# A four-layer graph network on one core: tanh halves combined on VectorE before the column sum on TensorE

### What does this kernel compute?

```python
node_proj = h @ Wf + bf                     # 1536 x 256
img_proj = img_feats @ Wi + bi              # 36 x 256
logits = (jnp.tanh(node_proj[:, None, :] + img_proj_n) @ Wa)[..., 0] + ba[0]
att = jax.nn.softmax(logits, axis=1)
img = jnp.einsum('nr,nrd->nd', att, img_n)
h1 = h @ Wn + bn
neigh = jax.ops.segment_sum(h1[src], dst, num_segments=N)
msg = neigh + img @ Wim + bim
out = jax.nn.relu(jnp.concatenate([msg, h1], axis=1) @ Wap + bap)
```

### Which lines change?

- A lot is now one group of regions with both channel halves: 27 lots. ScalarE writes the upper half to `upper` (one buffer) and the lower half to one of two `lower` buffers. VectorE multiplies the upper half by its Wa column in place, then multiplies the lower by its Wa column and adds the upper. TensorE sums over the partitions with a padded column of ones.
- The lots stand elsewhere in TensorE's order: one every second tile of the h1 loop from tile 4, then two in each tile of the aggregation (after its source tiles 5 and 11).
- The products of the image features with Wi and Wim take the features as weights (36 rows out) and the matrix as the moving operand; the results are copied out and transposed.
- The text projection is done by thirds, two of them ahead of the image product, in six banks.
- The small loads go into the loop over the basis chunks, the bias bn into `vt` early, and the store of the first adjacency behind the load of Wim.

```diff
-        tanh = part(adj_flat[2], 0, [2, 4, 512])
-        LOTS = 3 * 9 * 2
+        LOTS = 3 * 9
+        upper = part(adj_flat[2], 0, [4, 512])
+        lower = [[part(adj_flat[2], 8192, [4, 512])], [part(hflat, H1 + 12288, [3, 512]), part(adj_flat[2], 16384, [1, 512])]]
...
 # SyncE, in the loop over the basis chunks
+                if n == FIRST_SMALL:
+                    sp.wait_ge(c_ready, 8)
+                if FIRST_SMALL <= n < FIRST_SMALL + N_SMALL:
+                    to, of = small[n - FIRST_SMALL]
+                    sp.dma_start(to, of, allow_slow_non_contiguous=True).then_inc(weights["small"], 16)
...
-            sp.dma_start(as_dram, adj_flat[0]).then_inc(weights["as_out"], 16)
...
+            sp.wait_ge(weights["wim"], 16)
+            sp.dma_start(as_dram, adj_flat[0]).then_inc(weights["as_out"], 16)
...
 # VectorE
+            def halves(count):
+
+                for _ in range(count):
+                    n = n_halves[0]
+                    if n == LOTS:
+                        return
+                    n_halves[0] += 1
+                    dve.wait_ge(upper_ready, n + 1)
+                    dve.tensor_scalar(upper, upper, wa[:, 0:1], None, ALU.mult).then_inc(upper_scaled, 1)
+                    dve.wait_ge(upper_scaled, n + 1)
+                    dve.wait_ge(lower_ready, n + 1)
+                    g = 0
+                    for v in lower[n % 2]:
+                        groups = v.shape[1]
+                        x = dve.scalar_tensor_tensor(v, v, wa[:, 1:2], upper[:, g:g + groups, :], ALU.mult, ALU.add)
+                        g += groups
+                    x.then_inc(halves_ready, 1)
...
+                if i >= 2 and i % 2 == 0:
+                    halves(1)
...
                     dve.scalar_tensor_tensor(ua[:, i % 2, :], psum[:, i % 2, :], scl[:, 1:2], kit["bb"][:, 1, :], ALU.mult, ALU.add).then_inc(acc_read, 1)
+                    halves(2)
...
 # ScalarE
             for n in range(LOTS):
-                c, a, h = n // 18, n // 2 % 9, n % 2
+                c, a = divmod(n, 9)
+                if n:
+                    act.wait_ge(halves_ready, n)
+                for g in range(4):
+                    x = act.activation(upper[:, g, :], proj[:, 0, 512 * c:512 * c + 512], ACT.Tanh, bias=pbias[:, 0, 9 * g + a:9 * g + a + 1])
+                x.then_inc(upper_ready, 1)
                 if n >= 2:
-                    act.wait_ge(tanh_used, n - 1)
+                    act.wait_ge(halves_used, n - 1)
                 for g in range(4):
-                    x = act.activation(tanh[:, n % 2, g, :], proj[:, h, 512 * c:512 * c + 512], ACT.Tanh, bias=pbias[:, h, 9 * g + a:9 * g + a + 1])
-                x.then_inc(tanh_ready, 1)
+                    x = act.activation(lower_of(n, g), proj[:, 1, 512 * c:512 * c + 512], ACT.Tanh, bias=pbias[:, 1, 9 * g + a:9 * g + a + 1])
+                x.then_inc(lower_ready, 1)
...
 # TensorE
+            pe.wait_ge(weights["wf"], 16)
+            projected(0)
+            projected(1)
             pe.wait_ge(imgt_cp, 1)
             pe.wait_ge(weights["wi"], 16)
-            for h in range(2):
-                for k in range(8):
-                    x = pe.matmul(psum[:, 5, RG * h:RG * h + RG], wi[:, k, P * h:P * h + P], img_t[:, k, :], start=k == 0, stop=k == 7)
+            for k in range(8):
+                x = pe.matmul(psum[0:RG, 5, 0:PJ], img_t[:, k, :], wi[:, k, :], start=k == 0, stop=k == 7)
             x.then_inc(ip_ps, 1)
             x_turned(range(9, NT))
+            pe.wait_ge(ip_cp, 1)
+            for h in range(2):
+                x = pe.transpose(psum[:, 5, PJ + RG * h:PJ + RG * h + RG], g2[0:RG, P * h:P * h + P], ident[0:RG, 0:RG])
+            x.then_inc(ipt_ps, 1)
+            pe.wait_ge(pb_ready, 1)
+            projected(2)
...
+            def dots(j=5):
+
+                n = n_dots[0]
+                if n == LOTS or j not in (5, 11):
+                    return
+                n_dots[0] += 1
+                c, a = divmod(n, 9)
+                pe.wait_ge(halves_ready, n + 1)
+                for g in range(4):
+                    x = pe.matmul(psum[32 * g:32 * g + 32, LOGIT[c], :], one_pad[:, 31 - a:63 - a], lower_of(n, g), start=a == 0, stop=a == 8)
+                x.then_inc(halves_used, 1)
...
-            for k in range(4):
-                for c in range(8):
-                    x = pe.matmul(psum[:, 3, RG * k:RG * k + RG], wim[:, c, P * k:P * k + P], img_t[:, c, :], start=c == 0, stop=c == 7)
-            x.then_inc(gt_ps, 1)
-            pe.wait_ge(gt_ready, 1)
+            for c in range(8):
+                x = pe.matmul(psum[0:RG, 3, :], img_t[:, c, :], wim[:, c, :], start=c == 0, stop=c == 7)
+            x.then_inc(g_ps, 1)
```

More of the change, by code:

```diff
@@ L64, in program @@
         img_t = sb("img_t", [P, 8, RG], F32)
-        wa_pad = sb("wa_pad", [P, 2, 64], F32)
+        one_pad = sb("one_pad", [P, 64], F32)
+        wa = sb("wa", [P, 2], F32)
         pbias = sb("pbias", [P, 2, RG], F32)
@@ L108, in program, with lower_of @@
         LOGIT = (2, 3, 7)
-        tanh = part(adj_flat[2], 0, [2, 4, 512])
-        LOTS = 3 * 9 * 2
+        LOTS = 3 * 9
+        upper = part(adj_flat[2], 0, [4, 512])
+        lower = [[part(adj_flat[2], 8192, [4, 512])], [part(hflat, H1 + 12288, [3, 512]), part(adj_flat[2], 16384, [1, 512])]]
+        def lower_of(n, g):
+            return lower[n % 2][0][:, g, :] if n % 2 == 0 or g < 3 else lower[1][1][:, 0, :]
         base = {0: (adj_flat[2], 18432), 1: (adj_flat[0], 8192), 2: (hflat, H1)}
@@ L225, in program @@
         imgt_ps, imgt_cp, ip_ps, pb_ready = sem("imgt_ps"), sem("imgt_cp"), sem("ip_ps"), sem("pbias_ready")
-        tanh_ready, tanh_used = sem("tanh_ready"), sem("tanh_used")
+        ip_cp, ipt_ps, g_ps, g_cp = sem("ip_cp"), sem("ipt_ps"), sem("g_ps"), sem("g_cp")
+        upper_ready, lower_ready, upper_scaled, halves_ready, halves_used = [sem(x) for x in (
+            "upper_ready", "lower_ready", "upper_scaled", "halves_ready", "halves_used")]
         lt_ready, ln_ps, logit_ready, exp_ready, att_ready, att_ps, att_cp = [sem(x) for x in (
@@ L316, in _ @@
             load_chunk(3)
+            small = [
+                (bcol[:, 0:2], ins["L0_gnn_bf"].rearrange("(k p) -> p k", p=P)),
+                (bcol[:, 2:4], ins["L0_gnn_bi"].rearrange("(k p) -> p k", p=P)),
+                (bcol[:, 4:5], ins["L0_gnn_ba"].unsqueeze(0).broadcast_to([P, 1])),
+                (wa[:, :], ins["L0_gnn_Wa"].rearrange("(k p) o -> p (k o)", p=P)),
+                (epsc[:, 0:5], ins["L2_gnn_eps"].unsqueeze(0).broadcast_to([P, 5])),
+            ]
+            for l in range(2):
+                for t in range(2):
+                    small.append((gw[:, l, :, t], ins[f"L1_gnn_gate_w{l + 1}"][t].rearrange("(k p) o -> p (k o)", p=P)))
+            assert len(small) == N_SMALL
+            FIRST_SMALL = 8
             for n in range(CH):
@@ L337, in _ @@
                     sp.wait_ge(typed_summed, BLOCKS)
+                    sp.dma_start(vt[:, :], ins["L0_gnn_bn"].unsqueeze(0).broadcast_to([P, D])).then_inc(bb_in[0], 16)
                     sp.dma_start(wf, ins["L0_gnn_Wf"].rearrange("(k p) n -> p k n", p=P)).then_inc(weights["wf"], 16)
@@ L364, in _ @@
             sp.wait_ge(weights["ts_out"], 16)
-            bias(0, 0, ins["L0_gnn_bn"])
             bias(1, 0, ins["L0_gnn_bim"])
@@ L476, in _ @@
             pool.memset(gw[:], 0.0)
-            pool.memset(wa_pad[:], 0.0)
+            pool.memset(one_pad[:, 0:31], 0.0)
+            pool.memset(one_pad[:, 31:32], 1.0)
+            pool.memset(one_pad[:, 32:64], 0.0)
             pool.memset(bcol[:, 5:6], 1e-5).then_inc(c_ready, 1)
@@ L633, in _ @@
             dve.tensor_copy(img_t[:, :, :].rearrange("p k r -> p (k r)"), psum[:, 4, 0:8 * RG]).then_inc(imgt_cp, 1)
+            dve.wait_ge(ip_ps, 1)
+            dve.tensor_copy(g2[0:RG, 0:PJ], psum[0:RG, 5, 0:PJ]).then_inc(ip_cp, 1)
+            x_turned(range(9, NT))
             dve.wait_ge(weights["small"], 16 * N_SMALL)
-            dve.wait_ge(ip_ps, 1)
+            dve.wait_ge(ipt_ps, 1)
             for h in range(2):
-                x = dve.tensor_scalar(pbias[:, h, :], psum[:, 5, RG * h:RG * h + RG], bcol[:, 2 + h:3 + h], bcol[:, h:h + 1], ALU.add, ALU.add)
+                x = dve.tensor_scalar(pbias[:, h, :], psum[:, 5, PJ + RG * h:PJ + RG * h + RG], bcol[:, 2 + h:3 + h], bcol[:, h:h + 1], ALU.add, ALU.add)
             x.then_inc(pb_ready, 1)
-            x_turned(range(9, NT))
             dve.wait_ge(x_sq, NT)
@@ L643, in _ @@
                 dve.wait_ge(proj_ps, q + 1)
-                dve.tensor_copy(proj[:, h, 512 * c:512 * c + 512], psum[:, 6 + q % 2, :]).then_inc(proj_cp, 1)
+                dve.tensor_copy(proj[:, h, 512 * c:512 * c + 512], psum[:, q, :]).then_inc(proj_cp, 1)
             seen = [0]
@@ L704, in _ @@
             column_max(0, 1)
-            scale(None, kit["bb"][:, 0, :])
-            dve.wait_ge(gt_ps, 1)
```

(69 more changed lines are left out.)

### What does the profiler show before the change?

The page is one execution under the profiler, slowest core; times in us unless marked ns, Lnnn a source line. Parts: engine busy times, 40 slices in busy tenths (PEclk is TensorE's granted clock), DMA queues, the critical chain, the costliest instruction groups (busy, mean ns, idle before and its releaser), DMA issues.

```text
span 1973.2 us, 23191 instructions
## 1 busy us (share of the span) xinstructions
PE 1864.9 (95%) x7716; PEld 892.1 (45%) x7728; DVE 762.6 (39%) x1887; ACT 585.0 (30%) x1179; POOL 8.0 (0%) x27
## 2 busy tenths in 40 slices
PE   5898887899999899999999999999999999998998
PEld 3555554543334334444444444444444445444443
DVE  7887776242011451101122232434334342575133
ACT  2555555146662141111111000133232323222100
POOL 1000000000000000000000000000000000000000
PEclk9999999799999879999999999999999999999999
DMA  7999988801000340100001111700000010022011
GB/s 182 264 250 253 229 215 240 326 1 38 0 1 1 108 180 0 43 1 0 22 0 36 39 34 36 324 28 0 27 1 27 1 38 1 1 65 64 22 54 43
DMA packets 46809, 157.52 MB, mean 80 GB/s; under 512 B 8747, under 2 KB 10691, under 8 KB 38247
## 3 DMA queue, kind: packets, MB, share of 16 engines
q1 hardware_dynamic: 42160, 142.27, 24.0%
q10 hardware_dynamic: 4534, 13.78, 2.0%
HBM read 120.38 MB, written 35.65 MB: 79 GB/s over the span
## 4 chain that ended last, share of the span: by engine, by line
PE 80%; DMA 8%; DVE 5%; issue 2%; another core or an unknown queue 2%; DVEq 1%; ACT 1%; POOL 0%; ACTq 0%; POOLq 0%; SPq 0%
PE psum L1254 30%; PE psum L1240 30%; PE psum L1475 6%; DMA hs<-in_L_gnn_basis 5%; PE psum L1323 3%; PE psum L1376 2%; DMA adj<-in_L_gnn_basis 2%; PE psum L1426 2%; PE psum L1157 2%; PE psum L1178 2%; PE psum L1177 1%; DMA hs<-in_x 1%; PE psum L1333 0%; PE psum L1236 0%
## 5 line engine op out<-in xcount | busy, mean ns | idle before, releaser
L1254 PE MATMUL psum<-hs,adj 128*128 128x512 f16 x2880 | 640.8, 379 | 0.8 <-DVE hs L722 0.8
L1240 PE MATMUL psum<-wb,xt 128*128 128x512 f32 x1152 | 510.1, 600 | 4.2 <-DVE hs L860 3.4
L1254 PEld LDWEIGHTS psum<-hs,adj 128*128 128x128 f16 x2880 | 279.4, 98 | 352.4 <-issue 34.3
L1240 PEld LDWEIGHTS psum<-wb,xt 128*128 128x128 f32 x1152 | 218.4, 193 | 271.8 <-issue 271.2
L1006 ACT ACTIVATE adj<-hs,pbias 128x512 f32<-128x512 f32 x216 | 134.5, 708 | 86.1 <-PE psum L1323 86.1
L1043 ACT ACTIVATE ua<-ua 128x512 f32<-128x512 f32 x60 | 37.8, 629 | 332.3 <-DVE ua L869 184.6
L1475 PE MATMUL psum<-hs,adj 128*128 128x512 f32 x288 | 123.8, 592 | 0.0
L865 DVE SCALAR_TENSOR_TENSOR vt<-psum,scl,xt 128x512 f32<-128x512 f32 x60 | 44.9, 748 | 199.8 <-PE psum L1254 199.8
L801 DVE TENSOR_TENSOR vt<-psum,adj 128x512 f32<-128x512 f32 x24 | 16.6, 691 | 271.9 <-PE psum L1240 271.9
L1031 ACT ACTIVATE lnst<-lnst,bcol 128x1 f32<-128x1 f32 x24 | 7.1, 294 | 282.2 <-DVE lnst L781 282.2
L1240 PE MATMUL psum<-adj,xt 128*128 128x512 f32 x192 | 86.3, 592 | 0.0
(11 more groups left out here) (226 smaller groups left out, 1783.8 us busy)
## 6 DMA issues: line engine op xcount, KB each, us to landing
hs<-in_L_gnn_basis SPq DMA_DIRECT2D x38, 960.0 KB, 13.1
adj<-in_L_gnn_basis SPq DMA_DIRECT2D x26, 960.0 KB, 15.8
aw_scratch<-xt ACTq DMA_DIRECT2D x12, 768.0 KB, 9.6
adj<-aw_scratch SPq DMA_DIRECT2D x1, 9216.0 KB, 36.0
x_scratch<-adj SPq DMA_DIRECT2D x24, 256.0 KB, 2.1
hs<-x_scratch SPq DMA_DIRECT2D x24, 256.0 KB, 2.6
ts_scratch<-adj SPq DMA_DIRECT2D x1, 4608.0 KB, 21.2
as_scratch<-adj SPq DMA_DIRECT2D x1, 4608.0 KB, 32.2
```

What stands on the lines that cost most here:

```text
L1240: x = pe.matmul(psum[:, bank, :], xt[:, i, k, :], w[:, k, :], start=first and k == 0, stop=last and k == 3)
L1254: x = pe.matmul(psum[:, i % 2 + (4 * half if own else 0), :], adj[:, m, j, P * i:P * i + P], hs[:, t, half, j, :], start=n == 1 or (own an ...
```

### How long did it take before?

| | |
|---|---|
| time, median of 3 | 1976.14 us (1973.07 to 1979.45) |
| profiled execution, its own time | 1974.98 us |
| its span in the profile | 1973.2 us |
| TensorE matmuls busy | 1864.9 us (95%) |
| VectorE busy | 762.6 us (39%) |
| ScalarE busy | 585.0 us (30%) |
| chain that ended last | TensorE 80%, DMA 8%, VectorE 5% |

### What did the forecast say?

TensorE was taken to bound the kernel where the change acts. Terms: -28.9 (column sums) - 3 (Wim product) - 4 (other projection work) + 5 (aggregation loop) + 3 (h1 loop) = -28 us, giving 1948 us, range 1936 to 1962.

### What happened to the run time?

New time over old: 0.9843, so faster.

The changed kernel takes 1944.68 us (median of 4, 1938.78 to 1949.16) against 1975.2 us (median of 4) for the kernel before: a ratio of 0.9843, 95% interval 0.982 to 0.9867. It is faster by 30.5 us, 1.6%. The profiled execution is the fastest of the four (1938.78 us), so its stages add up to some 6 us more gain than the medians show (36.2 against 30.5 us).

The account below looks back on a forecast made before the run.

Parts of the forecast that it names:

- the removed sums: Column sums on TensorE: 54 lots become 27, at 1.07 us each, so 28.9 us go, all on the path.
- the new loop: Serial ScalarE and VectorE work per lot: costs about 5 us in the aggregation and 3 us in the loop over h1.
- The length of the loop: Aggregation: a lot's serial loop takes 7.6 us, two lots 15.3 to 16 us, against 15.0 us of TensorE per tile.
- the multiply-and-add over 2,048 elements: VectorE's part of each lot's loop: some 2.4 us, taken from 692 ns for 512 elements.
- 3 us in the h1 loop: Loop over h1: VectorE's 5.2 plus 2.4 plus at most 1.9 us, against TensorE's 9.3 us, loses 3 us.
- after the first slack: Aggregation: the loop exceeds TensorE's tile time by a small margin, about 5 us over eleven tiles once initial slack is used.
- The projections: Ahead of h1: 3 us from the Wim product, 4 us net from filled waits and a shorter image product.
- a 4.0 us wait for Wi: Ahead of the image product: two thirds of the text projection fill the 4.0 us in which TensorE waited for Wi.
- the half-speed clock there: Projections ahead of h1: set with two VectorE round trips against the savings, leaving 4 us net.
- 3 us for that product: Projection through Wim: 16 records of 512 columns, 6.8 us, replace 64 short matmuls, 9.75 us and a wait.

### Why was the prediction right, and which term was mis-sized?

- **Main cause.** The kernel got 30.5 us faster (1975.2 to 1944.7 us) by two separate gains. With the change to the tanh lots alone it took 1956.9 us against 1975.7, 18.8 us less: 27 lots of column sums, at 1.07 us each on a TensorE without a gap, are gone. The rest, 12.2 us by the medians (1956.9 to 1944.7), is mostly the shorter stretch of projections ahead of h1 (62.28 to 49.01 us in the profiled executions, 13.3 us), where TensorE no longer runs a good part at half clock (granted 0.50). With the text projection alone put back behind the image product, 15.2 us came back (1959.9 us); with the roles of the image products alone put back, 8.0 us (1952.6 us). The two overlap with what the loads do, and are not to be added.
- **The lots: right in kind and size.** The forecast took 28.9 us for the removed sums less 8 us for the new loop (in each lot ScalarE's upper half, its lower half and VectorE's multiply-and-add, one after another), 20.9 us net; the h1 loop and the aggregation shrank by 19.4 us when the lots were changed alone. In the changed kernel they shrank by 19.8 us (266.4 to 246.5 us), but 2.4 of these are h1's start at full clock, which the forecast had nowhere. The removed sums themselves were sized well: with VectorE's sum cut to a quarter the two stretches took 235.6 us, 30.8 less than before, or 28.4 without those 2.4.
- **The length of the loop: right, with loose working.** 7.6 us a lot were forecast, 7.62 and 7.50 measured; 2.4 us for the multiply-and-add over 2,048 elements were forecast, 2.35 measured. But the row that it was taken from (0.692 us for 512 elements) gives 2.8 us by proportion. The three lengths after show why less came out: 0.74, 1.82 and 2.35 us for 512, 1,536 and 2,048 elements, so some 0.2 us of each are fixed (an estimate from these three). The forecast did not have this, so its 2.4 was partly luck. And its three parts, 2.5, 2.5 and 2.4 us, make 7.4, not 7.6; the trace has 0.1 us at a hand-over. By the Trainium skill, "VectorE: DVE Perf Modes", Mode 2×_2P, an fp32 operation with one tensor can use both read ports and run at twice the rate of one with two tensors. This trace agrees: scaling 2,048 elements took 1.28 us, multiply-and-add 2.35 us, with the fixed part in both.
- **What the loop gives back: 8 us forecast, 11.0 measured, and in another place.** With VectorE's sum cut to a quarter the two stretches took 235.6 us in place of 246.5. The forecast had 3 us in the h1 loop (its own terms, 9.5 against 9.3 us for two tiles, give about 1), and 2.1 were measured, at that loop's end. It spread 5 us over eleven tiles of the aggregation "after the first slack", where 8.9 were measured. In fact there is no first slack: the first tile of the aggregation has no products behind it, so the second tile's two lots come too soon, and TensorE waits 0.80 and 3.86 us and then runs at half clock for some 5 us. Seven later tiles wait only 0.31 us each. With one lot in place of two in that tile the aggregation took 178.7 us in place of 185.7.
- **The projections: 7 us forecast, 13.3 measured. This is the term that was mis-sized.** The forecast counted a 4.0 us wait for Wi as filled and then set the half-speed clock there against the gain, as if it stayed. It went with the wait. In the profiled execution of the changed kernel the granted clock of this stretch is 1.00, before it was 0.76. That execution is a good one: two others with the same code there took 50.6 and 52.0 us at 0.93 and 0.87, and one with the code of before took 63.9 us at 0.77, so the gain was 10.3 to 14.9 us by these traces, above the 7 us in each. The same or like work shows the price: the image product 7.01 us before and 3.61 after (the old form of it took 3.70 at full clock, in the kernel before with TensorE's idle time filled), the 48 records of the text projection 23.8 us before and 20.9 at full clock (in the kernel with this projection behind the image product), the twelve records of the last three transposes 3.0 and 1.7. That makes 3.3 + 2.9 + 1.3 = 7.5 us by the clock, and 2.7 us more in the product with Wim. The forecast had 3 us for that product from its shape, 16 wide records in place of 64 short ones; the size was right, the reason was not. At full clock 32 short records took 3.66 us, so 64 would take some 7.3 (an estimate) against 7.06 for the wide ones: here too the gain is the clock, which falls during the 64 (10.59 us at 0.65 with the old roles put back). TensorE's busy time fell by 10.65 us in all (51.14 to 40.49), its idle time only by 2.6.
- **The order covers far more than the wait it was sized by.** The small loads no longer stand ahead of it in SyncE's queue, so the store of the third adjacency was issued at 339.9 us in place of 351.9, and Wi landed 22.1 us after its issue in place of 12.1. Only because 14.0 us of text projection stand ahead does this cost 0.42 us; with the order alone undone TensorE idled 15.15 us. That the earlier store is what held Wi back is read from the two traces; no run moved the store or the small loads alone.
- **The clock was not shown alone.** Filling TensorE's idle time in the kernel before kept the clock at 1.00 up to the end of the image product and halved that product, but the kernel took 1976.1 us against 1975.7, since the small loads held VectorE until 358.2 us and TensorE behind it. The 7.5 us are a reading of durations at both levels, not a run with the clock as the only difference. Also only read, not tried: moving the store of the first adjacency behind Wim. Before, Wim landed 35.2 us after its issue at 351.2, at 386.4 us; after, 19.5 us after its issue at 352.2, at 371.7 us, while TensorE began the product at 379.0 us. Without that move the product might not have begun before the old landing; no run shows it.
- **Open.** 2.8 us of the profiled difference lie in later layers, whose code is the same. The kernels of this study span 1304.5 to 1307.4 us there, with the changed kernel's profiled execution at the short end, so it is taken for scatter.

### To carry to other kernels

Where an engine idles for a load, price what its clock costs behind the wait as well as the wait: look up how long the same instruction takes at each granted clock. When work moves from a saturated engine into a loop between two others, compare loop time and the saturated engine's time per tile, and above all in the first and last tiles, where less work lies between two demands. A wait in one engine's order can hold another through copies that stand behind it, and then faster work ahead of it gains nothing.

### What did the hardware show unasked?

- The granted clock fell over 64 fp32 records of 36 columns with a full weight load each, although the 15.7 us ahead stood at 1.00: 0.65 on average over 11 us, and the 512-column records after them start at half speed (10.11 us for sixteen in place of 7.13). In the four traces with these 64 records the clock over them is 0.62 to 0.72; in the four with sixteen records of 512 columns for the same product, 7.06 us, it is 1.00. What in the short records makes the difference, the few columns or the weight loads, no run tells apart. The Trainium skill, "TensorE: Matmul & The Clock Gate", section "What's actually happening", says that the array's clock is gated by how busy TensorE has been and that activity releases it; TensorE's idle stretch of 15.1 us at 0.50 agrees; over the 64 records the clock fell while TensorE was busy for 10.6 of 11.05 us.
- The last stage ahead of x began at 335.7 to 347.3 us in the executions shown here: 335.7 to 340.7 with the small loads in their old place, 337.0 to 347.3 with them in the basis loop. Within each of the two groups the code up to there does the same work. That scatter is as large as what several of the edits changed, so they were judged by stages of the trace as well as by the total.
